# Last row's two inverse roots and its expert counts: from ScalarE and VectorE to GpSimd

### What is the reference?

```python
h = tok_ref(x, ...)                                  # (8, 375, 128)
o = attention(layernorm(h)) @ w_out + b_out
h = h + rmsnorm(o, out_norm_w)                       # inverse root 1: "norm2"
xf = layernorm(h)                                    # inverse root 2: "norm3"
logits = xf @ switch_w.T + switch_b
routes = argmax(softmax(logits)); oh = one_hot(routes, 16)
pos = cumsum(oh, axis=0)[routes] - 1                 # running counts: "counts"
keep = pos < capacity                                # capacity = int(1.2 * N / 16)
y = expert_w[routes] @ xf + expert_b[routes]
out = h + where(keep, y, xf) * max(softmax(logits))
```

### What was edited?

The last row's two roots and its counts leave ScalarE and VectorE, and the functions that the other rows use on GpSimd are called for it. They stand in GpSimd's list between the gathers: the first root after four gathers, the second after six, the counts after nine. ScalarE's load of the square root's table and its three activations are gone, as are VectorE's two reciprocals, its copy and its three adds.

```diff
@@ GpSimd, ending
                 fetch(0, 0, GJ)
                 fetch(1, 0, 1)
+                norm2(LAST, PRIOR)
                 fetch(1, 1, GJ)
+                norm3(LAST, PRIOR)
                 fetch(2, 0, GJ)
+                counts(LAST, PRIOR)
                 fetch(3, 0, GJ)
                 fetch(4, 0, GJ)
                 fetch(5, 0, GJ)
@@ ScalarE
-            def root_table():
-                after(act, c_xn, LAST, 1)
-                nc.scalar.activation(rs1[:, 0], ones[0:TP, 0:GJ], ACT.Sqrt)
-            def own_root2(b, prev):
-                after(act, c_ro, b, 1)
-                after(act, c_h2, prev, 1)
-                nc.scalar.activation(rs2[:, 1], rs2[:, 0], ACT.Sqrt).then_inc(c_rt2.sem, 1)
-            def own_root3(b, prev):
-                after(act, c_var2, b, 1)
-                after(act, c_xf, prev, 1)
-                nc.scalar.activation(rs3[:, 1], rs3[:, 0], ACT.Sqrt).then_inc(c_rt3.sem, 1)
...
-                root_table()
-                own_root2(LAST, PRIOR)
-                own_root3(LAST, PRIOR)
@@ VectorE
-            def own_norm2(b, prev):
-                after(dve, c_rt2, 0, 1)
-                vec.reciprocal(rs2[:, 1], rs2[:, 1]).then_inc(c_rs2.sem, 1)
-            def own_norm3(b, prev):
-                after(dve, c_rt3, 0, 1)
-                vec.reciprocal(rs3[:, 1], rs3[:, 1]).then_inc(c_rs3.sem, 1)
-            def own_counts(b, prev):
-                after(dve, c_cnt, prev, 4)
-                after(dve, c_pos, prev, 1)
-                vec.tensor_copy(cnt[:, 0, :], cnt[:, GJ, :]).then_inc(c_cnt.sem, 1)
-                after(dve, c_oh, b, 1)
-                for j in range(GJ):
-                    after(dve, c_cnt, b, j + 1)
-                    vec.tensor_tensor(cnt[:, j + 1, :], cnt[:, j, :], oh[:, j, :], ALU.add).then_inc(c_cnt.sem, 1)
...
                 own_tokens(PRIOR, 8)
-                own_norm2(LAST, PRIOR)
                 residual(LAST, PRIOR)
...
                 own_tokens(PRIOR, 11)
-                own_norm3(LAST, PRIOR)
                 normal2(LAST, PRIOR)
...
                 route(LAST, PRIOR)
-                own_counts(LAST, PRIOR)
                 spread_choice(LAST)
```

More of the change, by code:

```diff
@@ L266, in audio_tower @@
         c_m = counted("c_m", 1); c_rk = counted("c_rk", 1); c_ms = counted("c_ms", 1)
-        c_fin = counted("c_fin", 1); c_o = counted("c_o", 1); c_ss = counted("c_ss", 3); c_rs2 = counted("c_rs2", 1); c_rt2 = counted("c_rt2", 1); c_rt3 = counted("c_rt3", 1); c_ro = counted("c_ro", 1)
+        c_fin = counted("c_fin", 1); c_o = counted("c_o", 1); c_ss = counted("c_ss", 3); c_rs2 = counted("c_rs2", 1); c_ro = counted("c_ro", 1)
         c_on = counted("c_on", 1); c_h2 = counted("c_h2", 1)
```

### What does the profiler show before the change?

How to read it: one execution, slowest core, us unless ns; L and a number is a source line. 1 busy time by engine, 2 the same in 40 slices (tenths; PEclk the granted TensorE clock), 3 DMA queues, 4 the chain that set the end, 5 groups by cost and what they waited for, 6 DMA issues and landing times. The chain is left out here.

```text
span 396.6 us, 7950 instructions
## 1 busy us (share of the span) xinstructions
PE 376.3 (95%) x2706; PEld 327.8 (83%) x2706; DVE 332.4 (84%) x897; ACT 227.5 (57%) x431; POOL 144.2 (36%) x192
## 2 busy tenths in 40 slices
PE   8899989999999999999999999999999979999992
PEld 7677868898889889988888888888888869998892
DVE  3587759969897989799898989898998974988896
ACT  4643449816991599249933894389636832683200
POOL 6101200122177216821583148403830641106880
PEclk9999999999999999999999999999999989999998
DMA  7796002000200030002000200100000061241134
GB/s 222 190 230 231 2 1 75 11 2 27 59 2 20 3 84 2 21 1 84 2 22 1 84 3 14 52 2 2 16 7 0 16 174 32 66 135 31 39 82 128
DMA packets 16358, 21.58 MB, mean 54 GB/s; under 512 B 4882, under 2 KB 11880, under 8 KB 15886
## 3 DMA queue, kind: packets, MB, share of 16 engines
q1 hardware_dynamic: 12350, 18.30, 16.5%
q0 software_dynamic: 2880, 2.35, 2.5%
q10 hardware_dynamic: 1088, 0.42, 0.4%
HBM read 14.40 MB, written 6.62 MB: 53 GB/s over the span
## 5 line engine op out<-in xcount | busy, mean ns | idle before, releaser
L1073 PE MATMUL psB<-W2h,h1l 128*125 128x512 f32 x192 | 77.8, 405 | 1.4 <-DVE h1l L1603 0.8
L1075 PE MATMUL psB<-W2h,h1h 128*125 128x512 f32 x192 | 75.8, 395 | 0.0
L1074 PE MATMUL psB<-W2l,h1h 128*125 128x512 f32 x192 | 75.6, 394 | 0.0
L681 ACT ACTIVATE h2b<-h2b 125x512 f32<-125x512 f32 x48 | 30.1, 628 | 32.4 <-DVE h2b L1614 32.1
L1073 PEld LDWEIGHTS psB<-W2h,h1l 128*125 128x125 f32 x192 | 35.6, 185 | 9.4 <-DVE h1l L1603 1.1
L1075 PEld LDWEIGHTS psB<-W2h,h1h 128*125 128x125 f32 x192 | 35.6, 185 | 8.8
L1074 PEld LDWEIGHTS psB<-W2l,h1h 128*125 128x125 f32 x192 | 35.7, 186 | 7.3
L670 ACT ACTIVATE h<-psA,b1c 128x376 f32<-128x376 f32 x64 | 35.5, 579 | 8.3 <-PE psA L1044 8.0
L1614 DVE TENSOR_TENSOR h2b<-psB,b2r 125x512 f32<-125x512 f32 x48 | 32.9, 687 | 8.4 <-PE psB L1075 8.1
L535 POOL TENSOR_TENSOR sg<-euler,sg 125x6 f32<-125x6 f32 x8 | 11.8, 1481 | 65.6 <-DVE sg L1628 65.6
L595 POOL DMA_INDIRECT slot_x<-xf,idx_s x18 | 32.5, 1805 | 7.8 <-issue 7.8
(11 more groups left out here) (263 smaller groups left out, 972.0 us busy)
## 6 DMA issues: line engine op xcount, KB each, us to landing
xTf<-in_x_t SPq DMA_DIRECT2D x16, 187.5 KB, 2.6
xt<-in_x SPq DMA_DIRECT2D x8, 336.0 KB
slot_x<-eb_parts SPq DMA_DIRECT2D x2, 960.0 KB, 13.9
basef<-in_L_tok_W SPq DMA_DIRECT2D x1, 1024.0 KB, 7.0
ewT<-in_expert_t SPq DMA_DIRECT2D x1, 1024.0 KB, 9.7
ewf<-slot_x SPq DMA_DIRECT2D x2, 480.0 KB, 6.2
h2b<-slot_x SPq DMA_DIRECT2D x2, 480.0 KB, 8.1
slot_y<-h SPq DMA_DIRECT2D x4, 240.0 KB, 2.5
```

Source lines behind the costliest of these rows:

```text
L681: nc.scalar.activation(slot, slot, ACT.Gelu).then_inc(c_g2.sem, 1)
L1073: mm(ps, lo, W2h[:, k, :], start=k == 0, stop=False)
L1074: mm(ps, hi, W2l[:, k, :], start=False, stop=False)
L1075: last = mm(ps, hi, W2h[:, k, :], start=False, stop=k == HK - 1)
```

### What were the times without the change?

| | |
|---|---|
| time, median of 3 runs | 398.66 us (398.39 to 398.66) |
| the profiled execution: time, span | 398.39 us, 396.6 us |
| granted TensorE clock, mean | 0.993 |
| PE busy | 376.3 us (95%) |
| DVE busy | 332.4 us (84%) |
| ACT busy | 227.5 us (57%) |
| POOL busy | 144.2 us (36%) |

### Did it help?

New time over old: 1.0053, so slower.

The changed kernel takes 400.41 us (median of 12 runs) beside 398.35 us for the kernel before (12 runs): ratio 1.0053, 95% interval 1.0039 to 1.0068, that is 1.6 to 2.7 us slower. The profiled execution took 400.56 us, with a span of 398.6 us and a mean granted clock of 0.989.

What follows compares the result with a forecast made beforehand. The prediction took GpSimd's delayed last gather to bound the end: 4.4 us of new work, landing at 393.6, row 5 added by 394.6, 1 us later; less 0.3 at the store, +0.7, from 398.66 to 399.4 us (398.3 to 400.5).

Steps and rivals of the forecast that it cites:

- The path: At the end: GpSimd's new work delays the last gather, so VectorE adds row 5 1 us later than before.
- VectorE gains, by itself: VectorE's closing list: without counts (0.8 us) and first reciprocal (0.2 us) it alone would end near 392.6 instead of 393.65.
- GpSimd pays: Between GpSimd's gathers: first root 1.7 us, second 1.3, counts 1.4, in all 4.4 us; last gather ends near 391.7.
- The landing: After the last gather's end: landing takes about 1.9 us, as after the first gather, so row 5 lands at 393.6.
- the slack: Kernel before, between row 5's gathers landing and VectorE adding row 5 from about 392.85: roughly 3.7 us to spare.
- The store at the end: Row 5's store, last: it finds queues free of rows 3 and 4, giving back an estimated 0.3 us.
- row 5's additions: VectorE's end, after row 5 lands: three of nine instructions and a wake-up, 0.9 us, ending at 394.6.
- The rival: GpSimd's gathers restart without extra gap or operand waits: delay 3.3 us, row 5 lands 392.5, time 398.0; chance of faster 0.12.

Runs made afterwards that it cites:

- a probe on row 0's last gather: Changed kernel plus two ScalarE copies waiting for rows 0's and 2's gathers, stores of rows 7, 3, 4 held until row 5's gathers landed: 401.51 us (1 run).

### Why the direction was right and the size too small

The forecast was 399.4 us (398.3 to 400.5), 0.7 us slower; measured was 2.1 us slower (1.6 to 2.7), 400.41 beside 398.35 us. The path was foreseen: GpSimd's new work delays the last gather, and VectorE must wait for it. The loss was three times the forecast's. That 400.41 still lies just inside the range is partly luck: the forecast started from 398.66 us, the median of three runs, and twelve runs of the same kernel gave 398.35; 2.1 us on top of 398.66 would have been outside.

**The main cause, shown.** The last row's roots and counts stand between GpSimd's gathers, whose issue is paced by GpSimd's own time, and push the last one 4.2 us back: it ended 28.4 us after the start of the first gather before, and 32.6 us after the change. VectorE then waits 2.71 us for it at the very end, before it can add row 5. Experiments show it from both sides. The old kernel with only GpSimd's new work added, its results unused, was slower too (402.0 beside 398.89 us, ratio 1.0052 to 1.0115; its trace has 1.65 us of that behind the first gather, and the rest is open). The changed kernel with row 5's gathers left out was faster than the old one (398.2 beside 398.89 us, ratio 0.9952 to 0.9993), while the same cut in the old kernel changed nothing that can be told from noise (ratio 0.9971 to 1.0029). With the counts alone put back on VectorE the loss was gone (398.52 beside 398.89 us, ratio 0.9979 to 1.0013), since the gathers then ended 1.3 us sooner and VectorE waited 0.26 us.

**VectorE gains, by itself.** Forecast: its list would end about 1 us sooner, 0.8 for the counts and 0.2 for the first reciprocal, nothing for the second. Right: with row 5's gathers left out of both kernels, so that nothing makes VectorE wait, its list ended 33.9 us after the first gather's start instead of 34.8. The counts gave 0.76 us of it and the two roots together 0.13, since the second gave nothing: VectorE stood idle 0.33 us for GpSimd's power in place of a 0.17 us reciprocal. The forecast did not look at ScalarE. The change freed it of two table loads of 1.28 us each (at 360.90 and 373.05 in the trace before), and that gained nothing: after the second load it had still waited 0.46 us for VectorE.

**GpSimd pays.** Forecast: 1.7 us for the first root, 1.3 for the second, 1.4 for the counts, 4.4 in all. Measured: 1.57, 0.88 and 1.54, with slower restarts 4.2 in all. Right in sum to 0.2 us; the second root was put 0.4 too dear.

**The landing: the step that failed.** The forecast read a landing of 1.9 us off the stretch behind the first gather, and used it for the last one. The number was good for what it was read from: a probe on row 0's last gather gave 1.93 us. But row 5's took 3.25 us in the changed kernel. Runs split the difference, each by one trace. With the stores of rows 3 and 4 held it was 2.94 us, and 2.93 with row 7's held too; in the old kernel with GpSimd's extra work, these stores beside it, it was 3.01. So the stores cost 0.3 us at most. With row 5's gathers reading row 0's slots, which are all distinct, it was 2.46 us, and the kernel took 1.1 us more than the old one instead of 2.1; so about 0.8 lay in what was read: 306 of row 5's 375 tokens overflow, and the kernel points all of them at one slot. The 0.5 us from 2.46 down to row 0's 1.93 was not taken apart. With none of these stores beside them, row 0's last gather and row 5's took 1.93 and 2.93 us. A further gather issued behind row 5's did not speed it up (3.49 us). This mis-sized term is 1.35 us, and it was all on the path. It also made the slack too large: the forecast gave the gathers of the old kernel 3.7 us to spare; with the 2.93 us measured for row 5 without stores it was 392.85 - 387.22 - 2.93 = 2.7 us.

**The store at the end.** Forecast: the last store finds its queues free and gives back 0.3 us. Measured: from the end of VectorE to the end of the span 2.95 us before, 2.54 after: 0.4 us back.

**The sum redone with the measured terms.** The last gather ended at 387.22 before. Add 4.2 for the delay, 3.25 for landing, 0.9 for row 5's additions: 395.6 us, against 393.65 for VectorE's end before, so +1.9; less 0.4 at the store, +1.5 us. This is what the two traces show from the first gather on (37.8 against 39.3 us); that the medians are 2.1 us apart is not explained by it to the last 0.5. The forecast's own terms (4.4, 1.9, 0.9, less 0.3) come to 394.4 us for VectorE's end and +0.5 us in all; the forecast rounded up at each step and said +0.7.

**The rival.** It said that GpSimd would restart without a gap and that row 5 would land at 392.5, giving 398.0 us. Its delay of 3.3 us is too short by 0.9, and its landing by 1.35.

**What a gather of this size should take.** The Trainium skill, "DMA: Bandwidth & Descriptors", section "Anatomy of one DMA — SWDGE (gpsimd) path", gives a DMA issued by GpSimd a fixed 2.0 us plus its bytes over 436 GB/s; for a gather of 125 rows of 512 bytes that is an estimated 2.15 us. Row 0's last gather is near it only if it is counted from the end of its instruction (1.93 us; 3.2 us from the start), and row 5's 2.93 us for the same bytes, counted in the same way and without stores beside it, is not: the measurement decides. The same page, section "Issuing engines are not separate DMA queues", says that DMAs of all issuing engines run on the same 16 DMA engines and interleave; the 0.1 to 0.3 us by which row 5's gather landed sooner with the stores held are in keeping with it, but little more than the differences between traces.

### What carries over to other kernels?

An engine with a low busy share over the whole span can still own the critical resource at the end: before work is given to it, compare the moment its last result is ready with the moment it is needed, and spend only that slack. Here the work delayed the last gather by 4.2 us, more than the slack, and the roots' share of it alone cost nothing that the runs resolve and brought nothing. A landing time read from one gather did not hold for another that read memory in another way: look at what the indices are, above all when overflow is clamped to one slot, and read to the consumer's start, with the stores that will then be in flight.

### What did the runs show of the hardware that was not expected?

A gather that reads one address for most of its tokens landed later here. With no stores of rows 7, 3 and 4 beside it, of 125 tokens each: 1.93 us with no token on the shared slot, 2.51 us with 93, 2.93 us with 101 (and gathers of the same kind just ahead). Replacing row 5's slot numbers by distinct ones saved 0.79 us beside stores. How the time grows with the share of such tokens was not tried. Short stretches of the run with the two small copies on ScalarE and the last stores held show the difference, the first line in the middle of row 0's last gather, the others of row 5's gathers (us, busy per engine, clock, DMA share, GB/s):

```profile
364.70:365.00 0.30, 0.30 (x5) 0.30 (x5) 0.27 (x2) 0.00 (x0) 0.30 (x1) 1.00 0.51 137
```

```profile
392.70:393.00 0.30, 0.00 (x0) 0.00 (x0) 0.00 (x0) 0.00 (x0) 0.00 (x0) 0.50 0.47 45
393.00:393.30 0.30, 0.00 (x0) 0.00 (x0) 0.00 (x0) 0.00 (x0) 0.00 (x0) 0.50 0.11 14
393.30:393.60 0.30, 0.00 (x0) 0.00 (x0) 0.00 (x0) 0.00 (x0) 0.00 (x0) 0.50 0.18 41
393.60:393.90 0.30, 0.00 (x0) 0.00 (x0) 0.00 (x0) 0.00 (x0) 0.00 (x0) 0.50 0.22 44
393.90:394.20 0.30, 0.00 (x0) 0.00 (x0) 0.00 (x0) 0.00 (x0) 0.00 (x0) 0.50 0.20 43
```

Row 0's gather moved up to 137 GB/s and was through by 365.3; row 5's trickled at 14 to 45 GB/s until 394.2. Where in the memory path this arises was not tried.

The half microsecond ahead of the first gather: in the changed kernel's trace TensorE was granted 0.59 and 0.56 of its clock from 14 to 18 us, close to the lower of its two levels (1.2 of 2.4 GHz). Ahead of that, from 5 to 10 us, it had been busy for 3.9 of the 5 us at the full clock. The kernel before had 1.00 from 14 to 18 us, after 4.4 busy us of those 5, and had its dip, 0.83 on average, from 320 to 330 us. Two stretches of the changed kernel:

```profile
14.00:16.00 2.00, 2.00 (x6) 1.55 (x7) 0.86 (x2) 1.38 (x3) 0.00 (x0) 0.59 1.10 296
16.00:18.00 2.00, 2.00 (x6) 1.56 (x6) 0.24 (x1) 0.12 (x1) 0.20 (x1) 0.56 0.58 141
```

Among ten traces the start of the first gather lies between 357.58 and 359.51 us, although the work ahead of it is the same. Kernels that keep most of the change show either dip or neither, and the old kernel with GpSimd's extra work shows the early one too (0.56 and 0.59). So the 0.5 us was not put down to the change; whether it has any part in it stays open.
